# First attention: scores two groups ahead, and projections emptied before the exponentials

## The diff under test

Scores, row maxima and exponentials run two groups ahead of the transposes where they ran one ahead. The probabilities have four buffers (`slot`), sums and score banks still two. On ScalarE the exponentials of a group move behind the emptying of q, k1T and the copy of `pT`. On TensorE the k1T projections (`ka`, `kb`) move from the end of a group to its head. On VectorE the row maximum moves behind the copy of `attended`, and the emptying of k1T to the head of the group. The number of heads, the sizes of the operations and the other stages stay the same.

```diff
 FILLS_ROUND = ["pv0", "v3", "xt", "wo", "pv1", "k0", "q0", "pv2", "v0", "pv3", "k1", "q1",
-               "pv4", "v1", "ka", "pv5", "k2", "q2", "pv6", "v2", "kb", "pv7", "k3", "q3"]
+               "ka", "pv4", "v1", "pv5", "k2", "q2", "kb", "pv6", "v2", "pv7", "k3", "q3"]
...
-        probs = sb("probs", [P, 4096])
+        probs = sb("probs", [P, 6144])
...
-        pr = probs[:, 0:2048].rearrange("p (u r i k) -> p u r i k", u=2, r=2, i=2)
-        pT = probs[:, 2048:4096].rearrange("p (u r t s) -> p u r t s", u=2, r=2, t=4)
+        pr = probs[:, 0:4096].rearrange("p (u r i k) -> p u r i k", u=4, r=2, i=2)
+        pT = probs[:, 4096:6144].rearrange("p (u r t s) -> p u r t s", u=2, r=2, t=4)
...
 GpSimd
-                scale_probs(quad, quad % 2)
+                scale_probs(quad, quad % 4)
...
-            with pool.Fori(8, 4 * PAIRS) as two:
-                for unit in range(2):
-                    scale_probs(two * 2 + unit, unit)
+            with pool.Fori(4, 2 * PAIRS) as four:
+                for unit in range(4):
+                    scale_probs(four * 4 + unit, unit)
...
 ScalarE
-                at_least(act, pT_full, quad * 2 - 2)
+                at_least(act, pT_full, quad * 2 - 6)
...
             exps(0, 0)
+            exps(1, 1)

             def attention_round(r):
                 for g in range(8):
                     quad = r.pair * 8 + g
-                    if not (r.last and g == 7):
-                        exps(quad + 1, (g + 1) % 2)
-                    copy_pT(r, g, quad)
                     if not r.last:
                         if g == 0:
                             hi_of_fill(r, "xt")
-                        if g in (4, 6):
-                            hi_of_fill(r, "ka" if g == 4 else "kb")
                         if g % 2:
                             keep_q(r, g // 2)
+                    copy_pT(r, g, quad)
+                    if g in (3, 5) and not r.last:
+                        hi_of_fill(r, "ka" if g == 3 else "kb")
+                    if not (r.last and g >= 6):
+                        exps(quad + 2, (g + 2) % 4)
...
 TensorE
             scores(0, 0, 0, 0)
+            scores(1, 0, 1, 1)
...
-                    if not (r.last and g == 7):
-                        nxt = (g + 1) % 8
+                    if g in (4, 6) and not r.last:
+                        project_k1(r, "ka" if g == 4 else "kb")
+
+                    if not (r.last and g >= 6):
+                        nxt = (g + 2) % 8
...
-                        scores(nxt % 2, nxt // 2, nxt % 2, quad + 1)
+                        scores(nxt % 2, nxt // 2, nxt % 2, quad + 2)
...
-                        if g in (4, 6):
-                            project_k1(r, "ka" if g == 4 else "kb")
-                    transpose_probs(g % 2, quad)
+                    transpose_probs(g % 4, quad)
...
 VectorE
             row_max(0, 0)
+            row_max(1, 1)
+            invert_total(0, 0)

             def attention_round(r):
                 for g in range(8):
                     quad = r.pair * 8 + g
-                    if not (r.last and g == 7):
-                        row_max(quad + 1, (g + 1) % 2)
-                    if r.first and g == 0:
-                        invert_total(0, 0)
+                    if g in (4, 6) and not r.last:
+                        lo_of_fill(r, "ka" if g == 4 else "kb", r.pair)
                     if g == 1 and not r.first:
                         residual_and_v1(r, "wo", True, False, r.pair)
                     if not (r.first and g == 0):
                         keep_attended(r, g)
+                    if not (r.last and g >= 6):
+                        row_max(quad + 2, g % 2)
...
                     if not r.last:
                         if g == 0:
                             lo_of_fill(r, "xt")
-                        if g in (4, 6):
-                            lo_of_fill(r, "ka" if g == 4 else "kb", r.pair)
```

More of the change, by code:

```diff
@@ L266, in transformer @@
         total = sb("total", [P, 2, 4])
-        probs = sb("probs", [P, 4096])
-        w_raw = probs[:, 4096 - 3 * HD:4096].rearrange("p (w n) -> p w n", w=3)
-        pr = probs[:, 0:2048].rearrange("p (u r i k) -> p u r i k", u=2, r=2, i=2)
-        pT = probs[:, 2048:4096].rearrange("p (u r t s) -> p u r t s", u=2, r=2, t=4)
+        probs = sb("probs", [P, 6144])
+        w_raw = probs[:, 6144 - 3 * HD:6144].rearrange("p (w n) -> p w n", w=3)
+        pr = probs[:, 0:4096].rearrange("p (u r i k) -> p u r i k", u=4, r=2, i=2)
+        pT = probs[:, 4096:6144].rearrange("p (u r t s) -> p u r t s", u=2, r=2, t=4)
         rows = probs[:, 0:P]
@@ L379, in scale_probs @@
                 part = pr[:, unit].rearrange("p r i k -> p (r i) k")
-                pool.tensor_tensor(part, part, rec[:, unit, :].rearrange("p (h k) -> p h k", k=1).to_broadcast([P, 4, 256]),
+                pool.tensor_tensor(part, part, rec[:, unit % 2, :].rearrange("p (h k) -> p h k", k=1).to_broadcast([P, 4, 256]),
                                    ALU.mult).then_inc(probs_scaled, 1)
@@ L456, in keep_q, with exps @@
                 last.then_inc(misc_done[bank], 1)
-            def exps(quad, unit):
+            def exps(quad, slot):
+                unit = slot % 2
                 act.wait_ge(max_ready, quad + 1)
-                at_least(act, pT_full, quad * 2 - 2)
+                at_least(act, pT_full, quad * 2 - 6)
                 for r in range(2):
@@ L464, in exps @@
                         h = 2 * r + i
-                        last = act.activation(pr[:, unit, r, i, :], psS[:, unit, r, 256 * i:256 * i + 256], ACT.Exp,
+                        last = act.activation(pr[:, slot, r, i, :], psS[:, unit, r, 256 * i:256 * i + 256], ACT.Exp,
                                               bias=nmx[:, unit, h:h + 1], accum_out=total[:, unit, h:h + 1])
@@ L602, in scores, with transpose_probs @@
                 last.then_inc(scores_full, 1)
-            def transpose_probs(unit, quad):
+            def transpose_probs(slot, quad):
                 pe.wait_ge(probs_scaled, quad + 1)
@@ L610, in transpose_probs @@
                             c = 2 * i + kt
-                            last = pe.transpose(psT[:, r, c * P:(c + 1) * P], pr[:, unit, r, i, kt * P:(kt + 1) * P], ident[:])
+                            last = pe.transpose(psT[:, r, c * P:(c + 1) * P], pr[:, slot, r, i, kt * P:(kt + 1) * P], ident[:])
                     last.then_inc(pT_full, 1)
@@ L664, in attention_round @@
                     mm = g // 2
-                    if not (r.last and g == 7):
-                        nxt = (g + 1) % 8
+                    if g in (4, 6) and not r.last:
+                        project_k1(r, "ka" if g == 4 else "kb")
+                    if not (r.last and g >= 6):
+                        nxt = (g + 2) % 8
                         if nxt % 2 == 0:
                             for name in "qk":
-                                evacuated(r if g == 7 else prior, f"{name}{nxt // 2}")
-                        scores(nxt % 2, nxt // 2, nxt % 2, quad + 1)
+                                evacuated(r if g == 6 else prior, f"{name}{nxt // 2}")
+                        scores(nxt % 2, nxt // 2, nxt % 2, quad + 2)
                     if g == 1 and not r.first:
```

## What the kernel has to compute

```python
q = (queries @ wq_w + wq_b)            # 16 heads of 64
k_ext = concat([keys @ wk_w + wk_b, mk])
v_ext = concat([values @ wv_w + wv_b, mv])
scores = einsum('bhsd,bhtd->bhst', q, k) / sqrt(64)
attn = softmax(scores)
out = einsum('bhst,bhtd->bhsd', attn, v) @ wo_w + wo_b
x = x + out
```

## The kernel as it stood

| what | before |
|---|---|
| median of 3 runs | 804.09 us (803.25 to 804.28) |
| the profiled execution | 808.04 us, its span 806.3 us |
| TensorE matmul (PE) busy | 665.3 us, 83% |
| weight load (PEld) busy | 554.1 us, 69% |
| VectorE (DVE) busy | 489.3 us, 61% |
| ScalarE (ACT) busy | 348.9 us, 43% |
| GpSimd (POOL) busy | 270.4 us, 34% |
| first and last scaling of probabilities start at | 38.2 and 396.7 us |
| PE busy from 210 to 360 us | 139.3 of 150 us |
| DVE, ACT, POOL busy in the same | 98.0, 87.9, 52.6 us |

### Its profile

How to read it: one execution, slowest core, us unless ns; L and a number is a source line. 1 busy time by engine, 2 the same in 40 slices (tenths; PEclk the granted TensorE clock), 3 DMA queues, 4 the chain that set the end, 5 groups by cost and what they waited for, 6 DMA issues and landing times. The chain is left out here.

```text
span 806.3 us, 15810 instructions
## 1 busy us (share of the span) xinstructions
PE 665.3 (83%) x5534; PEld 554.1 (69%) x5534; DVE 489.3 (61%) x1333; ACT 348.9 (43%) x975; POOL 270.4 (34%) x280
## 2 busy tenths in 40 slices
PE   5697798989999999988568658999956893899985
PEld 5585677878777777876457535666636883788875
DVE  5677665666656666666857548877777531434343
ACT  2455455555656556564304135565531230444320
POOL 3055365332333333333200063534400473000473
PEclk8989898999999999999779859999975797799998
DMA  9200200000000000000056313434310002051144
GB/s 288 84 15 2 73 2 1 7 0 7 0 7 0 7 0 0 0 0 1 1 164 160 89 43 82 96 87 98 76 54 1 26 22 73 12 178 43 47 74 54
DMA packets 52588, 39.72 MB, mean 49 GB/s; under 512 B 4710, under 2 KB 46700, under 8 KB 52543
## 3 DMA queue, kind: packets, MB, share of 16 engines
q1 hardware_dynamic: 47278, 29.65, 13.2%
q0 software_dynamic: 4688, 8.24, 5.2%
q10 hardware_dynamic: 576, 1.25, 0.4%
HBM read 18.63 MB, written 5.77 MB: 30 GB/s over the span
## 5 line engine op out<-in xcount | busy, mean ns | idle before, releaser
L380 POOL TENSOR_TENSOR probs<-probs,rec 128x1024 f32<-128x1024 f32 x64 | 121.1, 1893 | 244.1 <-DVE rec L817 244.1
L465 ACT ACTIVATE probs<-psS,nmx 128x256 f32<-128x256 f32 x256 | 118.0, 473 | 121.0 <-DVE nmx L808 121.0
L808 DVE TENSOR_REDUCE nmx<-psS 128x4 f32<-128x1024 f32 x64 | 78.1, 1221 | 25.1 <-PE psS L600 24.7
L2163 DVE TENSOR_TENSOR m_a<-m_s,m_psU 128x256 f32<-128x256 f32 (+1 forms) x96 | 42.2, 443 | 67.6 <-ACT m_s L1976 67.5
L1976 ACT ACTIVATE m_s<-m_psG 128x256 f32<-128x256 f32 (+1 forms) x96 | 38.6, 402 | 94.8 <-PE m_psU L1888 94.8
L611 PE MATMUL psT<-ident,probs 128*128 128x128 f32 x512 | 72.2, 288 | 6.5 <-POOL probs L380 6.5
L600 PE MATMUL psS<-k,q 64*128 64x256 f32 x512 | 75.5, 416 | 0.0
L611 PEld LDWEIGHTS psT<-ident,probs 128*128 128x128 f32 x512 | 61.7, 149 | 8.4 <-POOL probs L380 8.3
L627 PE MATMUL psM<-probs,v 128*64 128x128 f32 x512 | 55.1, 294 | 9.5 <-ACT probs L475 9.5
L813 DVE COPY probs<-psT 128x512 f32<-128x512 f32 x64 | 44.1, 690 | 29.3 <-PE psT L611 29.3
L1880 POOL DMA_INDIRECT k1T<-expert_out,m_slot x32 | 31.0, 968 | 88.6 <-DMA expert_out<-m_eo 79.1
(11 more groups left out here) (272 smaller groups left out, 1681.5 us busy)
## 6 DMA issues: line engine op xcount, KB each, us to landing
s_kc<-k1T SPq DMA_DIRECT2D x16, 256.0 KB
s_k_blocks<-k1T SPq DMA_DIRECT2D x64, 48.0 KB
s_q_blocks<-s_q1T POOLq DMA_DIRECT2D x64, 48.0 KB, 2.2
sgu_raw<-in_L_ffn_rg SPq DMA_DIRECT2D x8, 256.0 KB, 3.2
sgu_raw<-in_L_ffn_ru SPq DMA_DIRECT2D x8, 256.0 KB, 3.9
rd<-in_L_ffn_rd SPq DMA_DIRECT2D x8, 256.0 KB, 4.3
s_k_blocks<-zeros SPq DMA_DIRECT2D x1, 2048.0 KB, 13.8
s_q_blocks<-zeros SPq DMA_DIRECT2D x1, 2048.0 KB, 10.2
```

Of the source, the lines that this page charges most:

```text
L380: pool.tensor_tensor(part, part, rec[:, unit, :].rearrange("p (h k) -> p h k", k=1).to_broadcast([P, 4, 256]), ALU.mult).then_inc(probs_sc ...
L465: last = act.activation(pr[:, unit, r, i, :], psS[:, unit, r, 256 * i:256 * i + 256], ACT.Exp, bias=nmx[:, unit, h:h + 1], accum_out=total ...
L808: dve.tensor_reduce(nmx[:, unit, :], psS[:, unit, :, :].rearrange("p r (i k) -> p (r i) k", i=2), AX_X, ALU.max, negate=True).then_inc(max ...
L2163: dve.tensor_tensor(dst, s[:, k % 2, 0:n], psU[:, k % 2, 0:n], ALU.mult).then_inc(a_ready, 1)
```

## Timing with the edit

Faster: a run takes 2.6% less time than it did.

The changed kernel takes 784.45 us (median of 4 runs, 784.22 to 786.68) against 804.18 us for the kernel before on the same chip. The ratio is 0.9735, 95% interval 0.9694 to 0.9776: about 20 us, by the ratio 2.6%, faster.

The account below looks back on a forecast made before the run. TensorE sets the pace in the first attention, idling mainly for VectorE to free psM banks; 9 us over seven passes and 4 us in the last give 804 - 13 = 791 us, 8 in 10 between 780 and 801.

Parts of the forecast that it names:

- The mechanism that I named: First attention, TensorE: moving the k1T projections to their group's head removes the k1T wait and most of attended's, about 2.6 us a pass.
- The term for steady passes: First attention, each pass: 2.6 us of bank waits saved less 1.3 us added, so 1.3 us gained.
- a loss of 1.3 us on the row maximum: VectorE, ahead of the pT copy: TensorE waits 0.7 us in one group, another 0.3 us in each k1T group.
- The last pass: Last pass of the first attention: attend's 9.5 us wait for ScalarE's pT copy loses about half, 4 us.
- over seven passes 9 us: First attention: the gain of 1.3 us a pass, taken over seven passes, gives 9 us.

## Looking back

### Why the prediction was right about the direction and half right about the size

The forecast was 791 us, 13 below 804; measured were 784.45 us, 20 below.

**The main cause.** With scores and exponentials two groups ahead, ScalarE empties q, xt and k1T out of PSUM, and copies the transposed probabilities, before it starts the exponentials; TensorE, which sets the pace, then hardly waits for a bank. In passes 4 to 7 its matmuls waited 10.3 us for the banks of attended and k1T before and 1.5 us after. It takes both parts. With the look-ahead and everything else in the old order a pass of the loop (the six in the middle) took 43.8 us, as before (43.9), and these waits were still 10.3 us. With ScalarE's new order and exponentials only one group ahead it took 55 to 56 us and the kernel 903.91. With both, and the k1T projections in their old place, it took 41.37 us and the kernel 776.15, and neither wait was left. The new order also holds VectorE's row maximum in its new place; with that alone undone in the change a pass still took only 42.54 us (the cost of the moved projections included), so half of the gain at least comes without it. What it adds when the projections stay in their old place was not run.

**The mechanism that I named was right, its cause was not.** I read 12.0 us of bank waits in TensorE between 150 and 350 us and said that they would go because the k1T projections move to the head of their group and ScalarE splits them ahead of the exponentials. They went (1.9 us left), but not through the move. With the projections and their splits moved and nothing else, TensorE waited 5.0 us for k1T in passes 4 to 7, against 4.9 before, and 6.6 us more for ScalarE's pT copy; the kernel got slower, 813.53 us against 803.15, though only 2.7 us of that lie in this stage. The change without the move takes 776.15 us and not 784.45. Its cost is VectorE's wait of 1.66 us for ScalarE's half at the head of the group and the split of 0.88 us that then stands ahead of the copy of attended.

**The term for steady passes fitted, in part by luck.** Forecast 1.3 us a pass, measured 1.6: the balance of a gain of 2.6 us (43.93 to 41.37) and about 1.0 us that the moved projections take back. I had put a loss of 1.3 us on the row maximum behind the copy of attended. The 0.5 us that attend waits there in group 2 is real, but with the row maximum put back a pass took 42.54 us against 42.36: the delay only moves to other groups. That the moved projections cost nearly as much as I had charged to the row maximum is luck.

**The last pass fitted in size; its reason is not shown.** I forecast 4 us because ScalarE's pT copy moves ahead of the exponentials; measured were 5.1 (38.16 to 33.04). TensorE's wait for that copy fell from 9.5 to 1.5 us, and 2.5 us of waiting for VectorE's half came up. But with the look-ahead and the old order, the copy still behind the exponentials, the pass was as short (32.85 us) although TensorE still waited 6.4 us for the copy. So the gain cannot be put down to the place of the copy, and by which steps depth alone brings it no run separates.

**The mis-sized term was "over seven passes 9 us".** It took all seven passes before the last for steady ones; they gave 19.2 us. The second gave 8.0 and the third 3.1. In the second pass before, VectorE's small operations stretched to 1.9 us beside GpSimd's preparation, TensorE stood for up to 2.3 us, and the granted clock then went to 0.50 for a stretch of 5 us. With that preparation taken out of the pass, the kernel before needed 46.35 us for it and not 53.34; the change needs 45.33 with it in place. In the new order such a delay no longer stops TensorE for long: its longest wait in that pass was 1.7 us, and between 118 and 128 us the clock stayed at 1.00. Depth alone did not do it (53.31 us); with the row maximum put back ahead of the copy of attended the pass took 48.22. I had read waits in the steady stretch only. The page's clock line, 40 slices of 20 us, showed 0.8 of full speed for 80 to 100 and for 120 to 140 us, inside this pass:

```profile
PEclk8989898999999999999779859999975797799998
```

The third pass before was 1.6 us longer than the fourth, and that too is the clock. TensorE waited the same in both, 0.6 us for k1T and 1.0 for attended around the middle, but in the third the granted clock then fell. These are the windows of the two places in the kernel before, third pass first (stretch and length, busy time and instructions of TensorE, its weight load, VectorE, ScalarE and GpSimd, then the granted clock, DMA share and GB/s):

```profile
168.00:174.00 6.00, 5.00 (x31) 4.08 (x31) 2.97 (x7) 3.27 (x11) 1.43 (x1) 0.72 0.00 0
214.00:220.00 6.00, 5.22 (x49) 4.51 (x50) 4.18 (x9) 4.19 (x16) 1.89 (x1) 1.00 0.00 0
```

The look-ahead with the old order shows it as well: its third and fifth pass, where the clock fell to about half (0.50 and 0.52 in stretches of 2 us) behind these waits, took 45.4 us, its fourth and sixth, where it did not, 43.8. The change, with the waits nearly gone, ran the whole loop from the third pass on at 1.00.

**What stays open.** Why the clock fell behind the same waits in one pass and not in the next; the preparation is not the reason, as the third pass stayed at 45.50 us without it. And the 2.6 us that came back after the last scaling, which lie within what that stretch varied by from kernel to kernel (407.2 to 413.3 us).

### What to carry to other kernels

A deeper buffer is worth what the order of the in-order engines makes of it: here depth with the old order left the loop as it was, the order without depth cost nearly 100 us, and both together took 2.6 us off a 44 us pass. Where one engine empties accumulators and also does long work that nobody needs yet, give it the slack first and then let it empty first. Split a change of several moves before trusting it: one of the moves here cost 8 of the 27 us that the others gained. And read the uneven passes too, not only the steady ones: here they held more than half of what the first seven gave.

### What the runs showed of the hardware

VectorE's operations on `xs`, which read and write SBUF, stretched until a GpSimd operation ended. The two took 0.59 us when GpSimd was idle, 1.88 us beside a cast (119.28 to 121.16, the casts until 121.08) and 2.15 us beside a scaling (241.25 to 243.40, the scaling until 243.32). The Trainium skill, "SBUF — State Buffer", section "Who interferes with whom", says that `tensor_scalar` operations, which these are, can enter a mode that takes the pair of ports shared with GpSimd, and that whichever engine issues first then holds the pair for its whole instruction while the other blocks fully; the trace agrees, as both ended 0.08 us behind GpSimd.

A wait of TensorE of 2.29 us was followed by 5 us at a granted clock of 0.50, so it cost more than its own length: in those 5 us 24 matmuls started, against 50 at 1.00 in the kernel after. A shorter wait did so only at times: behind the same 0.6 and 1.0 us the clock fell in the third pass of the kernel before (31 matmuls in 6 us) and stayed at 1.00 in the fourth (49).
